# An attention and fp4 MLP kernel: another prologue order, earlier stores at the handover, other planned latencies

**Profile.** One profiled execution on the slowest core, in us unless ns is written; L12 is line 12 of the kernel. 1 busy time (PEld: TensorE's weight loads), 2 busy tenths in 40 slices (PEclk: granted clock), 3 DMA queues, 4 the chain that ended last, 5 costly groups with the idle time before them and its releaser, 6 DMA issues.

```text
span 2374.4 us, 41469 instructions; the slowest of 8 cores (2346.9 to 2374.4 us)
## 1 busy us (share of the span) xinstructions
PE 2214.1 (93%) x12680; PEld 911.4 (38%) x12680; DVE 2086.2 (88%) x2616; ACT 1509.3 (64%) x1833; POOL 5.3 (0%) x24
## 2 busy tenths in 40 slices
PE   3778999999999999999998897999999999999997
PEld 2333333333333333333322223444444444444443
DVE  6678999989999999998999947988888988988887
ACT  0436789888999999998998983333333333333332
POOL 0000000000000000000000000000000000000000
PEclk9889999999999999999999998999999999999999
DMA  7432332323332222235223335333433343343332
GB/s 180 135 87 51 73 83 89 94 69 94 94 83 75 95 77 86 78 95 172 85 84 89 90 121 158 87 78 87 88 79 95 87 87 89 98 90 82 87 78 78
DMA packets 228419, 221.37 MB, mean 93 GB/s; under 512 B 170480, under 2 KB 171504, under 8 KB 226928
## 3 DMA queue, kind: packets, MB, share of 16 engines
q1 hardware_dynamic: 227760, 218.69, 34.9%
q10 hardware_dynamic: 448, 0.03, 0.0%
HBM read 138.45 MB, written 48.50 MB: 79 GB/s over the span
## 4 chain that ended last, share of the span: by engine, by line
PE 65%; DVE 12%; issue 9%; DMA 8%; ACT 4%; SPq 1%; DVEq 0%; POOL 0%; ACTq 0%; POOLq 0%
PE ps_o L1745 11%; PE ps_o L1695 9%; PE ps_o L1635 7%; PE ps_o L1697 6%; PE ps_a L1674 5%; PE ps_b L1674 4%; PE ps_a L1718 4%; PE ps_a L1721 4%; PE ps_b L1718 4%; PE ps_b L1721 4%; DMA rb<-rr_s 3%; ACT expb L1463 3%; PE ps_o L1718 3%; PE ps_o L1721 3%; DMA rr_s<-rr 2%
## 5 line engine op out<-in xcount | busy, mean ns | idle before, releaser
L1463 ACT ACTIVATE expb<-ps_a,nbias 128x1024 bf16<-128x1024 f32 x576 | 619.5, 1076 | 94.9 <-PE ps_o L1697 38.1
L1463 ACT ACTIVATE expb<-ps_b,nbias 128x1024 bf16<-128x1024 f32 (+1 forms) x576 | 592.0, 1028 | 40.3 <-PE ps_b L1674 22.2
L1695 PE MATMUL ps_o<-expb,VhX 128*128 128x512 bf16 (+3 forms) x1152 | 430.0, 374 | 25.2 <-DVE U L1111 22.6
L1697 PE MATMUL ps_o<-expb,VhX 128*128 128x512 bf16 (+3 forms) x1152 | 418.8, 366 | 0.0
L1745 PE MATMUL ps_o<-wd_sb,hqT 128*128 128x512 bf16 x1364 | 299.4, 379 | 0.1
L1674 PE MATMUL ps_a<-QT,KT 64*128 64x512 bf16 (+1 forms) x1152 | 219.7, 376 | 24.1 <-ACT expb L1463 15.1
L1674 PE MATMUL ps_b<-QT,KT 64*128 64x512 bf16 (+2 forms) x1152 | 212.8, 364 | 19.0 <-ACT expb L1463 12.0
L1718 PE MATMUL ps_b<-wg_sb,xqF 128*128 128x512 bf16 x512 | 195.4, 382 | 10.1 <-ACT hu L1504 10.1
L1695 PEld LDWEIGHTS ps_o<-expb,VhX 128*128 128x128 bf16 x1152 | 111.1, 96 | 233.2 <-issue 207.6
L1721 PE MATMUL ps_b<-wu_sb,xqF 128*128 128x512 bf16 x512 | 195.3, 381 | 0.0
L1718 PE MATMUL ps_a<-wg_sb,xqF 128*128 128x512 bf16 x512 | 194.0, 379 | 0.1
(11 more groups left out here) (142 smaller groups left out, 3275.5 us busy)
## 6 DMA issues: line engine op xcount, KB each, us to landing
x_t<-L_attn_x SPq DMA_DIRECT2D x32, 512.0 KB, 5.7
rb<-rr_s SPq DMA_DIRECT2D x128, 128.0 KB, 4.0
xr<-L_attn_x SPq DMA_DIRECT2D x31, 512.0 KB, 4.4
out<-g_sb SPq DMA_DIRECT2D x31, 512.0 KB, 3.1
qv<-L_ffn_w_gate SPq DMA_DIRECT2D x22, 512.0 KB, 4.0
qv<-L_ffn_w_up SPq DMA_DIRECT2D x22, 512.0 KB, 5.2
qv<-L_attn_x SPq DMA_DIRECT2D x22, 512.0 KB, 4.9
s_s<-st_s SPq DMA_DIRECT2D x32, 256.0 KB, 3.2
```

The lines of the kernel that those rows point to most:

```text
L1463: ac.activation(expb[:, e % NB, :, j0:512], simp[:, :, j0:512], AF.Exp, bias=nbias[:, s % 2, w:w + 1]).then_inc(ex_ac, 1)
L1695: pe.matmul(ao0[:, j0:512], VhX[:, k, 0:128], expb[:, e % NB, 0, j0:512], start=(k == 0), stop=(k == kvmax - 1), skip_group_check=True)
L1697: pe.matmul(ao1[:, j0:512], VhX[:, k, 64:192], expb[:, e % NB, 1, j0:512], start=(k == 0), stop=(k == kvmax - 1), skip_group_check=True).t ...
```

**Old kernel.**

| what | value |
|---|---|
| median of 3 executions | 2376.64 us (2376.01 to 2610.79) |
| profiled execution, its own time | 2376.23 us |
| its span, slowest core | 2374.4 us |
| spans of the 8 cores | 2346.9 to 2374.4 us |
| mean granted TensorE clock, by core | 0.983 to 0.985 |
| TensorE (PE) busy | 2214.1 us, 93% |
| VectorE (DVE) busy | 2086.2 us, 88% |
| ScalarE (ACT) busy | 1509.3 us, 64% |
| data moved | 221.37 MB, mean 93 GB/s |

**Task.**

```python
xn = layernorm(x)                                   # no gain
# attention branch
a = layernorm(xn) * ln_g + ln_b
q = a @ w_q.T                                       # [4096, 16 * 64]
k, v = split(a @ w_kv.T)                            # one head of 64
s = layernorm(causal_softmax(q k^T) v @ w_out.T) * lno_g + lno_b
# MLP branch; fq quantizes blocks of 16 to the fp4 grid and back
h = silu(fq(xn) @ fq(w_gate).T) * (fq(xn) @ fq(w_up).T)   # [4096, 2816]
out = x + s * silu(fq(h) @ fq(w_down).T)
```

**Patch.** The first four x tiles are loaded ahead of everything else, tiles 2 and 3 into the buffer `ot`. The engines wait for only part of GpSimd's constants. ScalarE, and no longer VectorE, empties the banks of the first transposes, of the Q weight transposes and of two projections, and of the last output projections as before. K's bias is copied between partitions by VectorE, and V's is broadcast by a product with ones (`VB`), in place of the trip through DRAM. The guards (bounds of the scores) of the first sweep are made for heads in two halves, and its first four pairs need only half of the Q projections; the rest of the prologue becomes background work in the first sweep. The first sweep has four buffers for U and two for the rows of reciprocals, later ones two and one as before. Output projections that fall two sweeps behind go ahead of other background jobs. The planner assumes 12 us instead of 9 from a reciprocal to the arrival of its rows after the first sweep, and 11 instead of 5 for most x tiles. Where attention hands over to the MLP, the store of output tile 29 is issued ahead of the second load of the down weights, and the wait for all these stores moves behind the first transpose of h.

```diff
--- before.py
+++ after.py
+NU = 4
 XQ = [t for t in range(2, 32) if t % 3 != 1]
...
+def uslot(n):
+    return n % 4 if n < 8 else n % 2
+
...
+def u_before(n):
+
+    return n - 4 if n < 10 else n - 2
...
+def heads(s, g):
+
+    return range(4 * g, 4 * g + 4) if s == 0 else range(8)
...
+def on_scalar(j):
+
+    return j[0] == "WQ" or (j[0] == "NT" and j[1] < 4) or (j[0] == "QP" and j[1] < 2) or (j[0] == "OP" and j[1] >= 28)
...
-    sp += [("x", 0), ("x", 1), ("lnrep",), ("w", 0), ("w", 1), ("w", 2), ("w", 3),
-           ("x", 2), ("x", 3)]
-    ve += [("st", 0), ("st", 1), ("ap", 0), ("ap", 1)]
-    ac += [("A", 0), ("A", 1)]
-    first = [("NT", 0), ("NT", 1), ("WQ", 0), ("WQ", 1), ("NT", 2), ("NT", 3)]
-    first += [("WQ", i) for i in range(2, 9)]
-    for j in first:
+    sp += [("x", 0), ("x", 1), ("x", 2), ("x", 3), ("lng",), ("w", 0), ("lnb",), ("w", 1),
+           ("w", 2), ("w", 3)]
+    ve += [("st", 0), ("st", 1), ("ap", 0), ("ap", 1), ("st", 2), ("st", 3), ("ap", 2),
+           ("ap", 3), ("wc", 0), ("br", 0), ("bk",), ("wc", 1), ("br", 1)]
+    ac += [("A", 0), ("A", 1), ("ev", 0), ("ev", 1), ("A", 2), ("A", 3), ("ev", 2), ("ev", 3),
+           ("ev", 4), ("ev", 5), ("R", 0)]
+    sp += [("w", 4), ("w", 5)]
+    for j in [("NT", i) for i in range(4)] + [("WQ", 0), ("WQ", 1)]:
         n = add_job(j)
         pe += [("bg", n, p) for p in range(2)]
...
-    urgent = []
+    urgent = [("K", 0), ("VB",), ("WQ", 2), ("QP", 0, 0), ("WQ", 3), ("QP", 0, 1), ("WQ", 4), ("QP", 0, 2),
+              ("WQ", 5), ("QP", 0, 3), ("WQ", 6), ("G1", 0, 0), ("QP", 0, 4), ("G2", 0, 0),
+              ("WQ", 7), ("G3", 0, 0), ("QP", 0, 5), ("V", 0), ("WQ", 8), ("QP", 0, 6),
+              ("QP", 0, 7), ("NT", 4), ("G1", 0, 1), ("NT", 5), ("G2", 0, 1), ("NT", 6),
+              ("G3", 0, 1), ("NT", 7)]
...
+        if can_qk and steps[qk][0] == 0 and steps[qk][1] >= 4:
+            can_qk = job_at("ev", "G1", 0, 1) <= t
...
             else:
-                for lst in (qts, urgent, ops, wo):
+                late = ops and ops[0][1] // 4 <= steps[min(qk, NE - 1)][0] - 2
+                for lst in (ops, qts, urgent, wo) if late else (qts, urgent, ops, wo):
                     if lst and ready(lst[0], t):
                         job = lst[0]
+                        break
+                    if lst is urgent and lst and lst[0][0] in ("G2", "G3") and lst[0][1] < 2:
                         break
         if swept >= 0 and swept < NS - 1 and job and not last_bg:
             left = sum(PIECES[j[0]] * PECOST[j[0]] for j in urgent) + (8 if urgent else 0)
...
+        while nea < len(jobs) and not on_scalar(jobs[nea]):
+            nea += 1
+        if nea < len(jobs) and at("pe", nea) <= t:
+            ac.append(("ev", nea))
+            d = 1.3 if jobs[nea][0] == "QP" else 1.05
+            done[("ev", nea)] = t + d + .1
+            nea += 1
+            return d
...
-            done[("fin", nrc)] = t + 9.
+            done[("fin", nrc)] = t + (9. if nrc < 8 else 12.)
...
+        if nw < 9 and at("w", nw) <= t and (nw < 4 or job_at("pe", "WQ", nw - 4) <= t):
+            ve.append(("wc", nw))
+            ve.append(("br", nw))
+            done[("wc", nw)] = t + 1.3
+            if nw + 4 < 13 and nw >= 2:
+                spev.append((t + 2.3, ("w", nw + 4)))
+                done[("w", nw + 4)] = max(t + 8., at("w", nw + 3) + 2.7)
+                if nw + 4 == 8:
+                    spev.extend([(t + 2.4, ("x", 4)), (t + 2.5, ("x", 5))])
+                    done[("x", 4)], done[("x", 5)] = t + 12., t + 14.
+            nw += 1
+            return 2.35
...
-                done[("x", nap + 2)] = t + 5.
+                done[("x", nap + 2)] = t + (5. if nap < 6 else 11.)
...
+        def xslot(t):
+
+            return ot[:, t % 2, :] if t in (2, 3) else x_t[:, t % 2, :]
+
+        def ubuf(n):
+
+            if uslot(n) < 2:
+                return U[:, uslot(n), :, :]
+            return ot[:, uslot(n) - 2, :].rearrange("p (a b) -> p a b", b=512)
+
+        def rbuf(n):
+
+            return st_s[:, 0, :].bitcast(F32) if rbslot(n) else rb[:]
...
+        NPO_V, NPO_A, NPO_P = 2, 4, 6
...
             load_wd(0, 1)
             store_s(NT - 4)
+            store_s(NT - 3)
             sp.wait_ge(bg_pe, len(jobs))
             load_wd(1, 6)
-            store_s(NT - 3)
             store_s(NT - 2)
             store_s(NT - 1)
             sp.wait_ge(aon_ve, 8 * NS)
             load_wd(6, 8)
-            for i in range(2):
-                sp.wait_ge(o_s[i], 16 * NT // 2)
             for t in range(NT):
                 transpose_h(2 * t)
                 if t == 0:
+                    for i in range(2):
...
                 out_gain(NT - 4)
+                out_ln(NT - 4)
                 a = round_sub(hg[:, 0, :], h_abs(0), a)
-                out_ln(NT - 4)
...
-                if n >= NU:
-                    ve.wait_ge(aon_ve, n - NU + 1)
-                ve.tensor_copy(U[:, n % NU, :, :], ps_o[:, 0:2, :]).then_inc(cp_ve, 1)
+                if u_before(n) >= 0:
+                    ve.wait_ge(aon_ve, u_before(n) + 1)
+                ve.tensor_copy(ubuf(n), ps_o[:, 0:2, :]).then_inc(cp_ve, 1)
...
+                elif it[0] == "bk":
                     ve.wait_ge(br_ve, 1)
-                    ve.tensor_tensor(bkv[:], brow[:, 0:1], scol[:],
-                                     ALU.mult).then_inc(bkv_ve, 1)
-                elif it[0] == "bq":
-                    ve.wait_ge(br_ve, 9)
-                    step(ve.tensor_scalar(bq[:], brow[:, 1:9], QSC, None, ALU.mult))
+                    ve.tensor_copy(bk2[0:64, :], bkv[0:64, :]).then_inc(bk_ve, 1)
+                    ve.tensor_copy(bk2[64:128, :], bkv[0:64, :]).then_inc(bk_ve, 1)
+                    ve.wait_ge(c_po, NPO_P)
+                    dv = U[64:128, 0, 0, 0:64]
+                    dvp = U[64:128, 0, 1, 0:96].bitcast(BF16).rearrange("p (a b) -> p a b", b=64)
+                    step(ve.tensor_scalar(dv, identb[64:128, 64:128], bkv[64:128, 0:1], None,
+                                          ALU.mult))
                     ve.wait_ge(dstep, nd)
+                    for a in range(2):
+                        step(ve.tensor_copy(dvp[:, a, :], dv))
+                        ve.wait_ge(dstep, nd)
+                        step(ve.tensor_tensor(dv, dv, dvp[:, a, :], ALU.subtract))
+                        ve.wait_ge(dstep, nd)
+                    ve.tensor_copy(dvp[:, 2, :], dv).then_inc(bv_ve, 1)
...
+            def evac_ac(n):
+
+                job = jobs[n]
+                bank = bgp[:, n % 2, :]
+                tr = bank.bitcast(BF16).rearrange("p (a b) -> p a b", b=128)
+                ac.wait_ge(bg_pe, n + 1)
+                if job[0] == "NT":
+                    ac.activation(xnlT[:, :, sl(job[1])], tr, AF.Copy).then_inc(bg_ac, 1)
+                elif job[0] == "QP":
+                    d = job[2]
+                    ac.wait_ge(br_ve, d + 2)
+                    ac.activation(sqb[:, d, :], bank, AF.Square, bias=bq[:, d:d + 1])
+                    ac.activation(QT[:, job[1], d, :], bank, AF.Identity,
+                                  bias=bq[:, d:d + 1]).then_inc(bg_ac, 1)
+                elif job[1] == 0:
+                    ac.activation(w_qkT[:, :, 1024:1152].rearrange("p a (h d) -> p a h d", d=64),
+                                  tr[:, :, 0:64].unsqueeze(2).broadcast_to([128, 8, 2, 64]), AF.Copy)
+                    ac.activation(w_vT[:], tr[:, :, 64:128], AF.Copy).then_inc(bg_ac, 1)
+                else:
+                    ac.activation(w_qkT[:, :, sl(job[1] - 1)], tr, AF.Copy).then_inc(bg_ac, 1)
 
             def out_rs(gt):
                 ac.wait_ge(omv_ve, gt + 1)
...
-            def kv_bias():
-
-                ac.wait_ge(bkv_ve, 1)
-                ac.dma_start(out=kvb_s, in_=bkv[:]).then_inc(o_kvb, 16)
-                ac.wait_ge(o_kvb, 16)
-                ac.dma_start(out=bk2[0:64, :], in_=kvb_s[0:64, :]).then_inc(d_kvb, 16)
-                ac.dma_start(out=bk2[64:128, :], in_=kvb_s[0:64, :]).then_inc(d_kvb, 16)
-                ac.dma_start(out=bvrep[:], in_=kvb_s[64:128, :].rearrange("a b -> b a")
-                             .broadcast_to([128, 64])).then_inc(d_kvb, 16)
-
...
+                elif kind == "VB":
+                    pe.wait_ge(bv_ve, 1)
+                    pe.wait_ge(c_po, NPO)
+                    dvp = U[64:128, 0, 1, 0:96].bitcast(BF16).rearrange("p (a b) -> p a b", b=64)
+                    for a in range(3):
+                        r = pe.matmul(bank[:, 0:64], onesb[64:128, :], dvp[:, a, :],
+                                      start=(a == 0), stop=(a == 2), skip_group_check=True)
+                    r.then_inc(bg_pe, 1)
                 elif kind == "V":
+                    if job[1] == 0:
...
```

More of the change, by code:

```diff
@@ L34, in sl, with rbslot, rb_before, uses @@
     return slice(i * n, (i + 1) * n)
+def uslot(n):
+    return n % 4 if n < 8 else n % 2
+def u_before(n):
```

(111 more changed lines are left out.)

267 lines of the change are left out of this document (117 added, 150 removed).

**Estimate beforehand.** No engine is full until the first exponential at 79.1 us; VectorE carries the prologue, then a weight tile is awaited. Start 33, handover 4 and middle 3 us sum to 40 us: 2337 us, between 2312 and 2360.

**After the run.** New time over old: 0.9749, so faster.

The kernel after takes 2317.87 us (median of 4, 2314.47 to 2319.44) against 2377.45 us (median of 4) before: ratio 0.9749, 95% interval 0.973 to 0.9769, 59.6 us less. The profiled execution spans 2296.3 to 2317.9 us on the eight cores, at granted TensorE clocks of 0.987 to 0.993. One execution of the kernel before took 2610.79 us, in a slower state of the chip in which a die's granted clock is lower; the ratios compare executions outside that state.

The account below looks back on a forecast made before the run.

Parts of the forecast that it names:

- the start: Prologue up to the first exponential: that exponential comes 31 us earlier, and 33 us are kept at the end of the start.
- the middle: Between start and handover: longer planned latencies save some in-order waiting, 3 us.
- the handover: Attention to MLP, where TensorE idles 12.2 of 160 us: earlier stores free the output buffers sooner, 4 us.
- The steps up to the projections: In the prologue: early loads land by about 20 us, then five projections of 3.43 us end near 41 us.
- the guard chain: After the five projections: this chain (73.0 to 79.1 us before) and a wait put the first exponential at about 48 us.
- the four projections moved behind it: Behind the first exponential: four projections, 14 us, move into a first sweep said to have room for them.
- The 11.75 us: In the prologue before the change: everything waits 11.75 us for a weight tile whose load is queued late.
- The strongest way to the other side: After the first sweep: 12 us row latency with two U buffers holds back copies and products, 56 us lost, 2396 us.

**Why the prediction was right in its range and wrong in its sum.**

The forecast was 2337 us, 2312 to 2360; measured were 2317.87 us, 59.6 us less than before where 40 had been forecast. The direction and the range held, but the forecast gave a gain of over 2% a chance of 0.36 and one within 2% a chance of 0.61; measured were 2.5%. On the mean of the eight cores the three terms came out at 28 us for the start (priced at 33), 26 for the middle from the third sweep to the end of attention (priced at 3), and about 2 for the handover and all of the MLP (priced at 4), 56 us in all in the profiled executions. That the total stayed in the range is partly luck: the start and the handover were priced too high, the middle far too low.

**The main cause.** Two parts of the change make the gain, and each brings more with the other. One is a number of the planner: it now assumes 12 us, not 9, from a pair's reciprocal to the arrival of its rows. With this number alone put back, the rest of the change left in, the kernel takes 2353.21 us, 0.9907 of the time before, where the whole change gives 0.9749: 0.0158 of 2377.45 us, 37.6 us of the 59.6, are there only with it. The other is the new prologue. With the longer latencies for the rows and for x alone, in the old kernel, 13.5 us are gained (0.9943), so the rest of the change brings 46 us more, and of that rest the handover and the priority of late output projections show no gain in the times when each is put back (0.9727 and 0.975). What within the prologue does it (order of loads, copies on ScalarE, half the projections, four buffers U) was not taken apart.

How the planner's number works can be read from the traces. Each engine runs its list in order, so a normalization that the plan puts 9 us behind its reciprocal stops VectorE, with other work ready behind it, when the rows come later. In the kernel before, on the slowest core, the rows of 48 pairs came 6.4 to 12.6 us after the reciprocal, at the median 8.1, and 17 of them after more than 9 us. VectorE waited for rows 32.4 us in 17 waits from 240 to 1340 us, and 1.9 us after the change; TensorE's wait for VectorE's copies of U fell with it, from 16.7 to 3.5 us. Among the eight cores of the kernel before, one that waited 8.2 us took 1143.0 us for the middle, and one that waited 32.4 took 1166.2. After the change all eight took 1130.0 to 1135.6.

**The middle, priced at 3 us.** This step failed by its size: 26 us arise there on the mean of the cores, 34 from the slowest core before to the slowest after. The mechanism was named (in-order waiting), its price was not read from the trace: the list of VectorE's waits held 32.4 us for the rows and 5.2 for x. A view of the waits of the engine that is over 90% busy would have given the term.

**The start, priced at 33 us.** The head start is 20.4 us at the first exponential (57.7 against 78.1 us), not 31, and 28 us on the mean of the cores when the third sweep begins (22.4 on the slowest). The steps up to the projections held: five of them end at 43.6 us, 41 had been forecast. That is partly luck, since only two ran at 3.43 us and three at 1.90 us; the trace before had both rates already (one projection in 3.43 us, then six in 10.67). What failed is the guard chain, the small steps from the last projection to the bound that the first exponential needs. It takes 5 us before (73.0 to 78.1 us), but 12 us after (45.5 to 57.7 us), as its steps now stand in lists between projections, copies and x tiles; the last of them runs 3 us late behind an x tile that is not there. Also, the four projections moved behind it were priced at 14 us by the slow rate, where at 1.90 us they are 7.6, and no reason was given why 33 us should be kept at the end of the start when 31 were won at the first exponential. The 11.75 us in which everything was said to wait for a weight tile were that load's way from issue to landing; VectorE stood still for it for 1.92 us.

**The handover, priced at 4 us.** No gain is shown: from the first gate product to the end the slowest core takes 959.7 us before and 959.8 us after, and with the handover alone put back 959.1 us, at a ratio of 0.9727 (0.9692 to 0.9762). On the mean of eight cores these are 958.6, 956.5 and 957.3 us. The 10.1 us wait of a gate product did go. But the transfer that had waited beside the load of the down weights, a store (15.12 us), only changed places with the transpose of h, which now takes 13.01 us. TensorE waits 4.7 us for that and runs on at a lower clock (0.83 in the next 20 us). The forecast took the idle time of a stretch as a wait that the change removes, and did not ask what would come to stand beside the same load.

**The strongest way to the other side.** Longer latencies with two U buffers were to hold back copies and with them products, 1 us in each of 56 pairs, which would have made the kernel slower. The mechanism is real and smaller. With the two latencies alone, in the old prologue, the kernel gains only 13.5 us (0.9943, 0.9922 to 0.9965) although the waits for rows fall to 2.3 to 5.3 us on every core: a copy of U stands behind a normalization, and ScalarE is idle 9.96 us at once in the fifth sweep (10.0 us on every core). The planner's own length grows by 15.5 us there, and by 4.6 us with the new prologue.

**The parts help each other.** The prologue and handover with the old latencies give 21 us (0.9911), the latencies alone 13.5, both 59.6: 25 us are there only with both. With the new prologue and the old latencies half of the early start is lost (33.5 us ahead at the third sweep, 16.5 at the eighth, with 31.8 us of waits for rows in between), and with the old prologue the latencies cost plan length. These two account for the direction; how the 25 us divide is open.

**What a wait costs.** With the rows' number alone put back to 9 us, the core with 13.3 us of waits for rows ends after 2309.3 us and one with 26.3 us after 2349.6. Of these 40 us, 11 stand before the third sweep and 27 arise in the middle. There the granted clock from 240 to 1340 us is 1.00 on the first core and 0.98 on the second; 0.02 of 1100 us is an estimate of some 20 us for the clock, beside the 13 us of waits. No run separated the clock from the waits.

On the clock, the kernel before shows the step directly. TensorE idles 10.12 us at the handover. Before, its granted clock is 1.00; after, products of 512 columns start every 0.43 us at a granted clock of 0.50, the 1.2 GHz level, and from 1479.7 us on every 0.21 us at 1.00, the 2.4 GHz level. The stretches around it, in the columns busy us of PE, PEld, DVE, ACT, POOL; PEclk; DMA share; GB/s:

```profile
1459.00:1465.00 6.00, 5.95 (x32) 2.82 (x29) 0.00 (x0) 0.00 (x0) 0.00 (x0) 1.00 0.78 270
1475.00:1479.60 4.60, 4.53 (x11) 1.65 (x12) 4.32 (x4) 0.97 (x3) 0.00 (x0) 0.50 0.59 185
1479.60:1485.00 5.40, 5.40 (x30) 2.84 (x29) 5.09 (x6) 1.89 (x4) 0.00 (x0) 1.00 0.36 70
```

The timeline of TensorE there (idle before in brackets):

```profile
1475.07 0.59 PE L1718 MATMUL ps_b<-wg_sb,xqF 128*128 128x512 bf16 x1 [10.12 <-ACT hu L1504]
1475.45 0.63 PE L1721 MATMUL ps_b<-wu_sb,xqF 128*128 128x512 bf16 x1
1475.88 0.63 PE L1718 MATMUL ps_b<-wg_sb,xqF 128*128 128x512 bf16 x1
...
1479.65 0.38 PE L1721 MATMUL ps_b<-wu_sb,xqF 128*128 128x512 bf16 x1
1479.86 0.38 PE L1718 MATMUL ps_b<-wg_sb,xqF 128*128 128x512 bf16 x1
```

The Trainium skill, "TensorE: Matmul & The Clock Gate", under "Loop structure matters more than you think", says that waiting for a DMA between products lets TensorE go cold. The trace agrees: the wait of 10.12 us goes back to a store of 15.12 us, and the rate behind it is half the rate of 5 us later.

**What to carry to other kernels.**

Where a planner fixes the order of in-order engines, its assumed latencies are tuning parameters like tile sizes. Compare each with all the trips in the trace and not with one or with their middle: here the median was 8.1 us, below the 9 us that the plan assumed, and yet 17 of 48 trips were longer and VectorE waited 32.4 us for them. 12 us, which 2 of the 48 exceeded, removed these waits; no value but 9 and 12 was tried. A longer plan is no sign against it: a plan that was 4.6 us longer by its own reckoning gave a kernel 38 us faster. But where the plan grew by 15.5 us, in the old prologue, 13.5 us were gained, so try the number again after every change of the order. Price such a change by the waits of the busiest engine, line by line, and compare the same stretch on all cores and not only the two slowest. A piece of the chain that is a DMA is its time from issue to landing, not the time that an engine stood still for it. Before taking a wait away beside a large load, look for the transfer that comes next beside the same load.

**What the hardware showed that had not been expected.**

- The small trips vary. In the kernel before, from 240 to 1340 us, the transfers that touch the rows' DRAM buffer (a store of 4 KB, loads of 128 KB) took 1.6 us at best, 3.8 at the median and 8.0 at worst, from the view of that tensor:

```profile
DMA to landing us min/median/max: 1.6/3.8/8.0
```

The Trainium skill, "DMA: Bandwidth & Descriptors", under "Latency and other measured facts", gives the access latency of HBM as 0.2 us on average and 2 us at high load. The spread here is wider, 6.4 us, but it is counted from issue to landing and so holds any wait in DMA queues as well; no run separated the two.
- The granted clock column reads 1.00 from 0 to 40 us in both kernels, and to 60 us in the kernel before. Yet a projection of eight products of 512 columns takes 3.43 us up to 32.5 us of the kernel after and 1.90 us from 34.3 us on; in the kernel before one takes 3.43 us at 52.0 us, and six take 1.78 us each from 57.1 us on. 3.43 us is 0.43 us a product, the rate that goes with a granted clock of 0.50 at the handover. So early in these traces the rate of the products changes where the column does not.
- The cores of one program had different luck with their DMAs: 8.2 us of waits for rows on core 0 before, 32.4 on core 3, and 20.6 us between their spans (2353.8 and 2374.4). The trips themselves differ: at the median 6.9 us on core 0 and 8.1 on core 3, and 9 against 17 of 48 over 9 us. After the change the row waits no longer order the cores: the longest span, 2317.9 us, belongs to the core with the shortest of them, 1.9 us. It started its third sweep last.
